# Two expert tiles' rows added by one-hot products instead of a scatter

## The edit

The last two of the 47 tiles are no longer scattered. Their rows' destinations are read early in the loop, turned into token numbers (`find_tokens`) and compared with the token numbers of each block (`match_tokens`, 16 operations of 128x256 spread over the loop), which gives one-hot matrices. After the loop TensorE multiplies those with the two tiles' results, 32 fp32 products, and VectorE adds the sums from PSUM to the residual in five parts (`add_placed`). Since rows of the second tensor that belong to these tiles are not written any more, the tensor is filled with zeros by four DMAs behind the weight loads. VectorE's order around the late entries changes, and the sync engine reads a batch of table entries two tiles later.

```diff
+    LAST = 2
...
+    SENT = NTILE - LAST
...
+        is_at = GROUP[NG - 3][0] * N
+        is_here = adjT[:, is_at:is_at + LAST * NT * P].rearrange("p (l i n) -> p l i n", l=LAST, i=NT)
...
+        def placed_bank(q):
+            if q < 3:
+                return bank[(0, 1, 4)[q]]
+            return bank[6][:, (q - 3) * 2 * D:(q - 2) * 2 * D]
...
+            y_rows = y_tokens.rearrange("(p r) d -> p r d", p=P)
+            for r in range(0, SLOTS // P, XG * TOPK):
+                sp.dma_start(y_rows[:, r:r + XG * TOPK], pad[:, 0:D].unsqueeze(1).to_broadcast([P, XG * TOPK, D])
+                             ).then_inc(y_cleared, 16)
...
             for t in range(EARLY, NTILE):
                 load_tile(t)
-                if t in FIRST and FIRST[t] + 1 < len(BATCHES):
-                    first_row_of.load(FIRST[t] + 1)
+                if t - 2 in FIRST and FIRST[t - 2] + 1 < len(BATCHES):
+                    first_row_of.load(FIRST[t - 2] + 1)
+                if t == XRING:
+                    last_row_of = Entries(sp, 0, 1, NULL_ROW, "last")
+                    last_row_of.load(FIRST[SENT])
+                    for n in range(LAST):
+                        sp.dma_start(last_dest[:, n, :], x_sorted[bass.ds(last_row_of.values[SENT + n], P), D:ROW]
+                                     ).then_inc(last_loaded, 16)
             for u in range(YRING):
-                sp.wait_ge(y_sent[u], 16 * len(range(u, NTILE, YRING)))
+                sp.wait_ge(y_sent[u], 16 * len(range(u, SENT, YRING)))
...
+            nc.gpsimd.iota(column_no[:], pattern=[[1, P]], base=0, channel_multiplier=0, **exact).then_inc(numbers_ready, 1)
+            nc.gpsimd.iota(block_base[:], pattern=[[-P, NT]], base=0, channel_multiplier=0, **exact).then_inc(numbers_ready, 1)
...
+            pool.wait_ge(y_cleared, 16 * (SLOTS // P // (XG * TOPK)))
+            for t in range(SENT):
                 send_y(t)
...
+            pe.wait_ge(matched, LAST * NT // 2)
+            pe.wait_ge(y_ready, NTILE)
+            for q, part in enumerate(PART):
+                for i in range(part.start, part.stop):
+                    to = placed_bank(q)[:, (i - part.start) * D:(i - part.start + 1) * D]
+                    for n in range(LAST):
+                        mm = nc.tensor.matmul(to, is_here[:, n, i, :], y_out[:, (SENT + n) % YRING, :],
+                                              start=n == 0, stop=n == LAST - 1)
+                mm.then_inc(placed, 1)
...
+            def find_tokens():
+                dve.wait_ge(last_loaded, 16 * LAST)
+                dve.wait_ge(numbers_ready, 2)
+                nc.vector.tensor_scalar(last_token[:], last_dest[:, :, 1].bitcast(I32), 1, None, ALU.arith_shift_right).then_inc(last_step, 1)
+                dve.wait_ge(last_step, 1)
+                nc.vector.tensor_copy(last_token_f[:], last_token[:]).then_inc(last_step, 1)
+                dve.wait_ge(last_step, 2)
+                nc.vector.tensor_tensor(in_block[:], block_base[:].unsqueeze(1).to_broadcast([P, LAST, NT]),
+                                        last_token_f[:].unsqueeze(2).to_broadcast([P, LAST, NT]), ALU.add).then_inc(last_step, 1)
+            def match_tokens(m):
+                n, i = m % LAST, m // LAST * 2
+                dve.wait_ge(last_step, 3)
+                nc.vector.tensor_tensor(is_here[:, n, i:i + 2, :], column_no[:].unsqueeze(1).to_broadcast([P, 2, P]),
+                                        in_block[:, n, i:i + 2].unsqueeze(2).to_broadcast([P, 2, P]),
+                                        ALU.is_equal).then_inc(matched, 1)
...
             late_a()
+            gated(1)
             late_b()
-            gated(1)
             hidden(3)
...
             tile_rest(6)
+            late_entries()
             hidden(5)
-            late_entries()
+            MATCH_AT = {XRING + 2 + m * 27 // (LAST * NT // 2): m for m in range(LAST * NT // 2)}
             for t in range(3, NTILE):
                 gated(t)
+                if t == XRING:
+                    find_tokens()
+                if t in MATCH_AT:
+                    match_tokens(MATCH_AT[t])
                 if t + 4 < NTILE:
                     tile_rest(t + 4)
                 if t + 3 < NTILE:
                     hidden(t + 3)
+            def add_placed(q):
+                part = PART[q]
+                dve.wait_ge(placed, q + 1 if q < 3 else len(PART))
+                nc.vector.tensor_tensor(x_mid[:, part, :], x_mid[:, part, :],
+                                        placed_bank(q).rearrange("p (i d) -> p i d", d=D), ALU.add).then_inc(base_ready, 1)
+            add_placed(0)
             for q, part in enumerate(PART):
+                if q + 1 < len(PART):
+                    add_placed(q + 1)
                 dve.wait_ge(z_loaded[q], 16)
                 nc.vector.tensor_tensor(z_buf[:, part, 0, :], z_buf[:, part, 0, :], z_buf[:, part, 1, :],
                                         ALU.add).then_inc(z_sum, 1)
                 dve.wait_ge(z_sum, q + 1)
+                dve.wait_ge(base_ready, q + 1)
                 nc.vector.tensor_tensor(x_mid[:, part, :], x_mid[:, part, :], z_buf[:, part, 0, :],
                                         ALU.add).then_inc(out_ready, 1)
```

More of the change, by code:

```diff
@@ L141, in graph_moe @@
         pad = sb("pad", [P, ROW])
+        column_no = sb("column_no", [P, P])
+        block_base = sb("block_base", [P, NT])
+        last_dest = sb("last_dest", [P, LAST, 2])
+        last_token = sb("last_token", [P, LAST], I32)
+        last_token_f = sb("last_token_f", [P, LAST])
+        in_block = sb("in_block", [P, LAST, NT])
         xgT = sb("xgT", [P, 2, 2, P], F32R)
@@ L201, in graph_moe @@
         z_buf = adjT[:, z_at:z_at + NT * TOPK * D].rearrange("p (i k d) -> p i k d", k=TOPK, d=D)
+        is_at = GROUP[NG - 3][0] * N
+        is_here = adjT[:, is_at:is_at + LAST * NT * P].rearrange("p (l i n) -> p l i n", l=LAST, i=NT)
+        assert z_at + NT * TOPK * D <= is_at and is_at + LAST * NT * P <= NT * N and SENT in FIRST
         W_STAGE, e = [], 0
@@ L305, in graph_moe @@
         y_psum = sem("y_psum")
+        y_cleared = sem("y_cleared")
+        numbers_ready = sem("numbers_ready")
+        last_loaded = sem("last_loaded")
+        last_step = sem("last_step")
+        matched = sem("matched")
+        placed = sem("placed")
+        base_ready = sem("base_ready")
         y_ready = sem("y_ready")
@@ L333, in graph_moe, with __init__ @@
         class Entries:
-            def __init__(self, eng, column, sets, most):
+            def __init__(self, eng, column, sets, most, name="entry"):
                 self.eng, self.column, self.most = eng, column, most
-                self.regs = [[eng.alloc_register(f"{eng.engine}_entry{i}_{j}") for j in range(BATCH)] for i in range(sets)]
+                self.regs = [[eng.alloc_register(f"{eng.engine}_{name}{i}_{j}") for j in range(BATCH)] for i in range(sets)]
                 self.values = {}
@@ L614, in _ @@
             send_rows(8, 0, 2)
-            for t in range(NTILE):
+            pool.wait_ge(y_cleared, 16 * (SLOTS // P // (XG * TOPK)))
+            for t in range(SENT):
                 send_y(t)
```

## What the kernel has to compute

```python
x = x + gnn(layernorm(x), adj)            # 2048 x 2048 normalised adjacency
h = layernorm(x)
probs = softmax(h @ gate_w + gate_b)
top_probs, top_idx = top_k(probs, 2)      # then scaled to a sum of 1
hidden = silu(h @ w1[e]) * (h @ w2[e])    # 16 experts, hidden size 256
expert_out = hidden @ w3[e]
x = x + sum over the token's two experts of weight * expert_out
```

## Baseline

| What | Value |
|---|---|
| median of 3 runs (lowest, highest) | 209.93 us (209.01, 210.56) |
| the profiled execution | 209.51 us, span 207.7 us |
| TensorE matmul busy | 186.9 us, 90% |
| VectorE busy | 146.8 us, 71% |
| GpSimd busy | 107.6 us, 52% |
| scatters of finished tiles, L588 | 47, mean 982 ns |

### One profiled run, no edit

How to read it: one execution, slowest core, us unless ns; L and a number is a source line. 1 busy time by engine, 2 the same in 40 slices (tenths; PEclk the granted TensorE clock), 3 DMA queues, 4 the chain that set the end, 5 groups by cost and what they waited for, 6 DMA issues and landing times. The chain is left out here.

```text
span 207.7 us, 4451 instructions
## 1 busy us (share of the span) xinstructions
PE 186.9 (90%) x1376; PEld 161.5 (78%) x1376; DVE 146.8 (71%) x520; ACT 106.1 (51%) x250; POOL 107.6 (52%) x149
## 2 busy tenths in 40 slices
PE   6999999999999999999999999899999999997000
PEld 6999877777779999999998777788888888886000
DVE  1779999889608799989786787566666666664055
ACT  2297989899511354433112554466666666664000
POOL 5443224333302375865883877666666666666300
PEclk9999999999999999999999999999999999999755
DMA  5999999999909919561111622553332222000098
GB/s 207 357 423 418 325 387 393 401 406 269 92 7 318 356 61 280 154 215 42 38 40 40 145 40 64 147 125 83 88 88 73 78 71 73 33 14 5 4 342 260
DMA packets 30475, 36.14 MB, mean 174 GB/s; under 512 B 4696, under 2 KB 27362, under 8 KB 28404
## 3 DMA queue, kind: packets, MB, share of 16 engines
q1 hardware_dynamic: 27632, 31.54, 47.8%
q0 software_dynamic: 2528, 4.24, 6.1%
q10 hardware_dynamic: 292, 0.07, 0.2%
HBM read 29.42 MB, written 7.40 MB: 177 GB/s over the span
## 5 line engine op out<-in xcount | busy, mean ns | idle before, releaser
L588 POOL DMA_INDIRECT y_tokens<-a_rows x47 | 46.2, 982 | 22.7 <-issue 21.3
L576 POOL DMA_INDIRECT x_sorted<-a_rows,slot x32 | 32.5, 1016 | 16.9 <-issue 8.8
L732 PE MATMUL two_banks<-support,adjT 128*128 128x128 f32 x320 | 40.0, 278 | 0.0
L732 PEld LDWEIGHTS two_banks<-support,adjT 128*128 128x128 f32 x320 | 37.3, 192 | 0.0
L961 ACT COPY adjT<-two_banks 128x1024 f32<-128x1024 f32 x32 | 30.9, 1020 | 8.6 <-PE two_banks L668 8.6
L668 PEld LDWEIGHTS two_banks<-ident,a_rows 128*128 128x128 f32 x256 | 28.7, 141 | 6.1 <-issue 6.0
L668 PE MATMUL two_banks<-ident,a_rows 128*128 128x128 f32 x256 | 30.6, 273 | 0.0
L1154 DVE TENSOR_REDUCE row_sum<-a_rows 128x1 f32<-128x2048 f32 (+1 forms) x15 | 26.4, 1780 | 0.0
L1054 ACT COPY a_rows<-bank 128x256 f32<-128x256 f32 x47 | 17.6, 374 | 16.8 <-PE bank L823 15.7
L1402 DVE TENSOR_TENSOR xgT<-two_banks,xgT 128x128 fp32r<-128x128 f32 x47 | 13.6, 290 | 6.9 <-ACT xgT L1046 2.2
L823 PE MATMUL bank<-ident,a_rows 128*128 128x128 f32 x94 | 18.0, 273 | 0.0
(11 more groups left out here) (162 smaller groups left out, 357.2 us busy)
## 6 DMA issues: line engine op xcount, KB each, us to landing
a_rows<-in_adj SPq DMA_DIRECT2D x16, 1024.0 KB, 7.0
a_rows<-x_sorted SPq DMA_DIRECT2D x47, 65.0 KB, 1.9
w_raw<-in_L_ffn_w SPq DMA_DIRECT2D x6, 384.0 KB, 5.2
w_raw<-in_L_ffn_w SPq DMA_DIRECT2D x2, 768.0 KB, 5.4
adjT<-y_tokens SPq DMA_DIRECT2D x3, 512.0 KB, 4.8
x_sorted<-pad SPq DMA_DIRECT2D x17, 65.0 KB, 7.0
x_mid<-in_x SPq DMA_DIRECT2D x4, 256.0 KB, 6.2
w_raw<-in_L_ffn_w SPq DMA_DIRECT2D x2, 512.0 KB, 4.2
```

The costliest lines, as they stand in the source:

```text
L576: nc.gpsimd.indirect_dma_start(x_sorted, bass.IndirectOffsetOnAxis(ap=slot[:, u, k, t:t + 1], axis=0), rows[:, u, t, k, :], None).then_inc ...
L588: nc.gpsimd.indirect_dma_start(y_tokens, bass.IndirectOffsetOnAxis(ap=xg[:, t % XRING, D + 1:ROW].bitcast(U32), axis=0), y_out[:, t % YRIN ...
L732: mm = nc.tensor.matmul(acc_bank(g)[:, t * D:(t + 1) * D], blocks[:, first + t, j, :], scaled[:, j, :], start=j == 0, stop=j == NT - 1)
```

## Timing with the edit

The kernel needs nearly the same time, 0.5% more.

The changed kernel takes 209.99 us (median of 20 runs, 208.04 to 211.38); the kernel before, run beside it 20 times, takes 209.06 us (207.62 to 210.56). The ratio is 1.005, with a 95% interval of 1.003 to 1.0069: about 1.0 us slower, small but clear. The profiled execution of the changed kernel took 210.12 us, its span is 208.4 us.

The account below looks back on a forecast made before the run. The expert loop was taken as bound by TensorE, the end as a chain from last scatter to last store. 2.77 - 1.4 + 0.35 gave about 1.7 us less: 208.3 us predicted, range 206.8 to 210.3.

Parts of the forecast that it names:

- the sum: Whole kernel: 2.77 us from dropped scatters, less 1.4 for added sums, plus 0.35 from the order; about 1.7 us less.
- the 2 MB of zeros: Clearing the scattered rows: said to run when the DMA engines are mostly free; no term in the sum.
- The gain of the tail: After the loop: loads of scattered rows begin 2.77 us earlier, three added sums cost about 1.4; gain 1.35 us.
- the price of the products: After the loop: TensorE's 32 fp32 products take about 4 us, ending by 197.5 us beside the wait for loads.
- the row of 320 records: Profile row used for the products' price: read as 320 products of that shape taking 40.0 us.
- The matches fit: Expert loop: each match about 0.42 us on VectorE, against about 0.5 us spare per tile; sixteen should mostly fit.
- the feared 0.2 us for each match: Expert loop, strongest opposing case: matches don't fit, sixteen cost 0.2 us each; 3.2 us lost, time 211.4 us.
- The order around the late entries: Loop: late entries ahead of one hidden product, table read about 0.35 us sooner, shortening TensorE's 0.81 us load wait; 0.35 gained.

## Afterwards

### Why the prediction was wrong

The forecast was 208.3 us, about 1.7 us under the then known 209.93 us (the sum, 2.77 - 1.4 + 0.35 = 1.72, gives 208.2). The measured median of 209.99 us lies inside its range of 206.8 to 210.3, but the kernel got slower by 0.5% (interval 0.3% to 0.7%) where a gain was forecast. That the time is inside the range is luck: the kernel before, run again 20 times, takes 209.06 us, from which the same sum would have given 207.3, and a gain at the tail hides part of a loss that the sum didn't have. That loss is the main cause: filling the second tensor with zeros costs 2.0 us in the changed kernel and 2.5 us when put alone into the kernel before. Point by point:

- **The step that failed: the 2 MB of zeros were given no cost, because they run when the DMA engines are mostly free.** This is the main cause. The same fill put alone into the kernel before made it slower by a ratio of 1.0122 (interval 1.0085 to 1.0159), 2.5 us; the changed kernel without it took 207.74 us against 208.41 us of the kernel before, a ratio of 0.9956. In the kernel before the DMA share of 0.44 from 88 to 98 us is an average: 1.11 in its first 2 us, 0.11 from 92 to 94 us, and where the fill is issued, from 86 us on, it is 0.92 already. The fill raised the share of the stretch to 1.09, and the scatters of token rows, which share the 16 engines with it, landed late: one scatter that ScalarE waits for took 5.49 us instead of 3.25. The Trainium skill, "DMA: Bandwidth & Descriptors", section "Queues, rings and completion order", says that each DMA engine goes round the queue rows that have work, a packet at a time; the trace agrees in so far as these scatters kept landing during the fill and only took longer.
- **Why a late scatter stops TensorE.** Once landed, the scatter frees one of four row buffers. ScalarE waits for that buffer in the middle of its program, and behind it come weight copies, VectorE's low parts, its choice of experts and TensorE's ranks. In the kernel before this wait was 1.22 us and TensorE never felt it; with the fill it is 3.41 us and TensorE stood 1.94 us. With eight buffers instead of four and the fill still running, the ratio went from 1.005 to 0.9974 (interval 0.9936 to 1.0013), TensorE didn't idle there, and two scatters of the same stretch still took 5.7 to 5.9 us to land.
- **The clock nearly doubled the loss.** After standing 1.94 us TensorE was granted 0.62 of its clock from 98 to 102 us, a mean between its levels of 1.2 and 2.4 GHz; the next 32 matmul records took 5.45 us instead of 3.82, another 1.6 us. The Trainium skill, "TensorE: Matmul & The Clock Gate", section "Part 1: The HAM clock gate", has the clock follow how busy TensorE has been; the trace agrees, since the fall comes right behind the wait in both kernels that have the fill and four buffers, and doesn't come in the one with the fill and eight.
- **Part of the loss came back, and how is not settled.** Of the 3.65 us, 0.66 us came back by the first expert tile and 1.15 us from there to tile 9, where the kernel before waits 0.63 us for VectorE and 0.81 us for a load. From the first tile's transpose to that of tile 9 the kernel before takes 16.28 us, the changed one 15.13 us, the kernel before with only the order around the late entries moved 15.16 us, and the kernel before with the fill alone 15.96 us. So the moved order, more than slack, may have given back most of the 1.15 us; but with eight buffers and the same order it was 16.20 us, so one profile of each doesn't decide it.
- **The gain of the tail was right: 1.35 us forecast (2.77 - 1.4), 1.18 us measured** from the last weighting to the end (15.30 us before, 14.12 us after, and 14.13 us with eight buffers). The loads of the scattered rows were issued 0.78 us after the start of the last weighting instead of 3.38 us, 2.60 us earlier (2.77 forecast). About 0.2 us of that went to waiting for the products, and the stretch from the first old sum to the end, with the three added sums in it, grew by 1.21 us (1.4 forecast).
- **But the price of the products was half of what they cost.** Forecast: 4 us for 32. The changed kernel's trace shows 64 matmul records for them and 7.39 us of TensorE (3.81 us from 194.78, then 3.74 us from 198.43, which overlap a little and end at 202.17): an fp32 product of this shape leaves two records, so the row of 320 records read for the price was 160 products. VectorE's second added sum waited 1.10 us for them and the first old sum (of a token's two loaded rows) followed it at 199.23 us. The loads were issued at 195.06, and in the kernel before it took 3.96 us from there to the first old sum, which makes an estimate of 199.02: so the products cost only 0.2 us, and there is no slack left.
- **The matches fit, as forecast.** From tile 9 to the last weighting the lag grew by 0.29 us, with sixteen matches and the search for tokens in it; the feared 0.2 us for each match didn't come. Of the six kernels profiled, the three without matches took 60.80 to 60.89 us over that stretch and the three with them 61.13 to 61.25 us, so all sixteen together cost about 0.3 us.
- **The order around the late entries was booked as 0.35 us; it isn't shown.** The order moved alone measured a ratio of 0.9989 (interval 0.9949 to 1.0029). Traces of two kernels with that order show the load issued 0.63 and 0.40 us earlier than in the kernel before, and TensorE's wait behind it gone in the first and 0.85 us in the second.

Without the fill the changed kernel wins 0.9 us (ratio 0.9956, interval 0.9921 to 0.9991), which fits the tail's 1.18 us less the loop's 0.29 us. What stays open is whether the order adds its 0.35 us, which is smaller than the interval of these measurements, and how often the tail runs at the lower clock. That was seen in one of three profiles; there the tail took 15.63 us, so its gain was gone.

### What to carry to other kernels

Before a bulk DMA is put into a stretch that looks free, list the small transfers in flight there and follow who waits for their landing: a ring of buffers that is long enough for landings of 3 us can be too short for 5.5 us. A new preparatory step (a fill, a table, a mask) needs its own line in the sum even if it is far from the stage that is being improved. And when a price per product is read from a group of the profile, first count the records that one product leaves.

### What the runs showed of the hardware

A fill of 2 MB from a broadcast row kept the DMA engines at a share of 1.12 for about 8 us (90 to 98 us; the profile's share can pass 1), and the median time to landing of the seven row scatters issued from 86 to 98 us rose from 2.6 to 5.4 us, though they come from another engine's queue. The lines of the kernel before and of the changed one:

```profile
x_sorted<-a_rows,slot POOLq DMA_INDIRECT x7, 2.6
x_sorted<-a_rows,slot POOLq DMA_INDIRECT x7, 5.4
```

A wait of TensorE of about 2 us, in a stretch where it had been busy without a gap, was followed by some 4 us at a granted clock of 0.62 (0.59 with the fill alone put into the kernel before). A wait of 0.94 us up to 86.3 us, in the changed kernel with eight row buffers, left the clock at 1.00. At the start of the one-hot products, which follow several steps with gaps, the clock was 1.00 in two profiles (the changed kernel with four and with eight row buffers) and 0.50 in a third (without the fill), with the same instructions in the steps ahead of it in all three; at 0.50 the first added sum started 1.54 us later (4.10 against 2.56 us after the last weighting).
